# Spreading the context keys over the heads on GpSimd: one operation of 128x1232 or four of 128x308

## The chip, the cores and the metric

The kernel runs on the eight cores of one Trainium2 chip. Every core runs the same program on its own 128 of the 1024 tokens (2 sequences of 512 tokens), with nothing exchanged between the cores. The metric is the device time of the slowest core in microseconds. Before the change it is 342.67 us, the median of 3 runs (342.55 to 343.15).

## What is computed

Four transformer layers in a row on `x` of 2 x 512 tokens with 128 channels, 16 heads of 8 channels, each layer modulated by a conditioning vector, with a context of 77 tokens for the cross attentions. Cut to what matters:

```python
def cross(h, ctx, w_q, b_q, w_kv, b_kv):            # layers 0, 2 and 3; layer 1 keeps the 16 best keys only
    q = (h @ w_q + b_q).reshape(B, L, 16, 8)
    k, v = split((ctx @ w_kv + b_kv).reshape(B, 77, 2, 16, 8))
    scores = einsum('bqhd,bkhd->bhqk', q, k) / sqrt(8)
    return einsum('bhqk,bkhd->bqhd', softmax(scores), v)

x = layer0(x)   # self attention over 512 keys, cross attention, MLP with gelu
x = layer1(x)   # attention in windows of 64, top-16 cross attention, SwiGLU
x = layer2(x)   # self attention with rotary positions and a block mask, cross attention, MLP
x = layer3(x)   # cross attention alone
```

## The kernel before

Each core computes layers 0 and 1 for all 512 tokens of its sequence, in four streams of 128 tokens (`b` = 0 to 3), since the self attention of layer 2 needs every key; from there on it follows its own 128 tokens. The work is cut in pieces such as `("hT", (stage, b), 0)`, `("m", ...)` or `("kb", c)`. A planner in Python (`program`) gives each piece a time on each engine and so writes out one fixed order of pieces for each engine: PE_ORDER, DVE_ORDER, ACT_ORDER, POOL_ORDER and SP_ORDER. In the kernel each engine goes through its order and waits on semaphores that count finished pieces.

Scores of a cross attention are one product for several heads: the keys of the context are laid out as `KCB` (128 channels x 16 heads x 77 keys), in which a head's columns are zero outside of that head's 8 channels. Pool makes this in the piece `kb` (line 920): the keys `ctx_k` (128x77), repeated for the 16 heads, times the column of each head in `cols`, repeated for the 77 keys. There are four of them, one for each cross attention, in two buffers: `kb` 0 and 1 early, behind each other in POOL_ORDER, and `kb` 2 and 3 late, after the last readers of the first two. TensorE reads KCB in the piece `tk` (line 1554), after `wait_ge(s_blocks, c + 1)`.

What stands around them in Pool's order: early, `cn` (line 890), `kb` 0, `kb` 1, then `late_constants` (the mask, line 859), then `gate` 0 and 1 (lines 932 and 934: products of weight matrices of 128 or 512 columns with a gate row that VectorE makes in line 1392). Late, in the preparation of the self attention of layer 2: `("ha", (3, 3), 0)`, `kb` 2, `ln` of stream 2, `kb` 3, `ln` of stream 1. An `ln` on Pool is a power of the variance (`rstd`, line 870) and the normalized tokens `xhat` (line 874), which TensorE transposes (`hT`, `turn`, line 1402).

VectorE in the same stretches: early, the maxima of the score blocks (`mx`, line 1317), the values of the context (lines 1382 and 1385), and the piece `m`, four linked operations on 128x8 elements, each of which waits for the one before (lines 1207, 1208, 1210 and 1211: the maxima split in three bfloat16 parts); TensorE turns the result in `mT` (line 1402), and one such chain stands at 53 us and one at 62 us. Late, rotary positions and splitting of the queries and keys of layer 2 (lines 1307, 1310, 1313, 1190 to 1197), copies of what TensorE stacks from them (lines 1238 and 1243, from line 1462), and the gated MLP (`hb`, line 1368). TensorE's order there is `hT` of streams 2 and 1, `k`, `ks`, `v` of stream 2, `k` of stream 1, then the stacks. `keep_warm` (line 1418) puts a fixed number of products without use before a piece.

Of the kernel before, what the change touches and what calls it, by code (L numbers as in the profile page):

```python
# [6 lines left out]
ALU = mybir.AluOpType  # L7
# [11 lines left out]
P = 128  # L19
# [4 lines left out]
H, D = 16, 8  # L24
LC = 77
# [6 lines left out]
G, HG = 4, 4  # L32
# [489 lines left out]
def bias_row(u, which):  # L522

    s = u[0]
    i = GATE_OF.get((s, which))
    if i is None:
        return "cp0" if s == CROSS0 else "p3"
    return i if i in BIASED else None
# [13 lines left out]
def pixart_four_layers(nc, x_in, ctx_in, cmask_in, smask_in, w_in, wc_in, ada_in, raw_in, col_in, vrow_in,  # L542
                       row_in, ident_in, rope_in, out):
    with ExitStack() as stack:
        def sb(name, shape, dt=F32):
            return stack.enter_context(nc.sbuf_tensor(name, shape, dt))

        def sem(name):
            return stack.enter_context(nc.semaphore(name))
# [42 lines left out]
        ctx_k = sb("ctx_k", [P, NCTX, LC])  # L592
        KCB = sb("KCB", [P, 2, H, LC])
# [74 lines left out]
        s_blocks = sem("context_keys_spread")  # L668
# [72 lines left out]
        def unturned(b, n):  # L741

            return PQ_others[:, b - 1, n % PQ_SLOTS[b], :] if b else PQ[:, n % PQ_SLOTS[b], :]
# [14 lines left out]
        def col(name, i=0, n=1):  # L758
            at = COL_AT[name][0] + i
            return cols[:, at:at + n]  # L760
# [7 lines left out]
        def tokens_of(ap):  # L768
            return ap.rearrange("p b t -> p (b t)")
# [18 lines left out]
        def tiles_of(s, which):  # L788

            return TH if s == SELF2 and not which else TQ[s]  # L790
# [40 lines left out]
        @block.gpsimd  # L831
        def _(pool):
            chain = [0]

            def link(ins):

                chain[0] += 1
                ins.then_inc(s_pchain, 1)
                pool.wait_ge(s_pchain, chain[0])

            link(pool.memset(half_neg[:, :], -0.5))
            link(pool.memset(ones_row[:, :], 1.0))
            pool.memset(KS[QK_ROWS:ROWS, :, :].bitcast(F32), TWO_ONES).then_inc(s_ones, 1)
            pool.wait_ge(s_ones, 1)

            def constants():
                pool.wait_ge(s_cols, 16)

                for name, n, sign in (("k1", SLOTS, -1), ("kc0", 1, -1), ("kc1", 1, 1), ("kc3", 1, -1)):
                    pool.tensor_scalar(col(name, 0, n), col(name, 0, n), sign * SCALE, None, ALU.mult).then_inc(s_scaled, 1)  # L850

                pool.wait_ge(s_cm, 16)
                pool.tensor_scalar(cmask[:, :], cmask_u8[:, :], -1.0, NEG, ALU.add, ALU.mult).then_inc(s_const, 1)
                pool.wait_ge(s_const, 1)

            def late_constants():
                pool.wait_ge(s_late, 32)

                pool.tensor_scalar(mask_q[:, :], mask_u8[:, :], -1.0, NEG, ALU.add, ALU.mult).then_inc(s_cmask, 1)

            def do(x):
                if x == ("ln", BOTH, 0):
                    pool.wait_ge(variance.sem, variance[x])
                    pool.tensor_tensor(tokens_of(rstd), tokens_of(veps), half_neg[:, :], ALU.pow).then_inc(rstd_ready.sem, 1)
                    constants()
                elif x[0] == "ln":
                    (s, b), which = x[1:]
                    n = tiles_of(s, which)
                    pool.wait_ge(variance.sem, variance[x])
                    pool.tensor_tensor(rstd[:, b, 0:n], veps[:, b, 0:n], half_neg[:, 0:n], ALU.pow)\  # L870
                        .then_inc(rstd_ready.sem, 1)
                    pool.wait_ge(rstd_ready.sem, rstd_ready[x])
                    for t in range(n):
                        ins = pool.tensor_scalar(xhat[:, b, t, :], X[:, b * TH + t, :], mv[:, b, t, 0:1],  # L874
                                                 rstd[:, b, t:t + 1], ALU.subtract, ALU.mult)
                    ins.then_inc(normed.sem, 1)
                if x[0] == "keep":

                    u, n = x[1:]
                    b = u[1]  # L880
                    pool.wait_ge(taken_out.sem, taken_out[u, n, 3])
                    pool.wait_ge(emptied_by_scalar.sem, emptied_by_scalar[("tk", u, n)])
                    exps = unturned(b, n)[:, 0:4 * LC]
                    taken = left[:, b, n % 2].rearrange("p i k -> p (i k)")
                    link(pool.tensor_scalar(taken, taken, NEG, None, ALU.is_le))  # L885
                    pool.tensor_tensor(exps, exps, taken, ALU.mult).then_inc(top_kept.sem, 1)  # L886
                if x[0] == "cn":
                    for n in range(2):
                        pool.wait_ge(variance.sem, variance[("cn", n)])
                        pool.tensor_tensor(ctx_rstd[:, n:n + 1], ctx_veps[:, n:n + 1], half_neg[0:LC, 0:1], ALU.pow)\  # L890
                            .then_inc(rstd_ready.sem, 1)
                if x[0] == "onT" or (x[0] == "ha" and x[2] == 0):

                    (s, b), which = x[1], int(x[0] == "ha")
                    row = bias_row(x[1], which)
                    if row is not None:
                        if row in ("cp0", "p3"):
                            pool.wait_ge(s_vrows, 16)
                            at = VROW_AT[row][0]
                            row = vrows[:, at:at + C]  # L900
                        else:
                            pool.wait_ge(weighted.sem, weighted[row])
                            row = rowg[:, BIASED.index(row), :]
                        if s or which:
                            pool.wait_ge(normed.sem, normed[("ln", (s, b), which)])
                        else:
                            pool.wait_ge(s_normed, 1)
                        xs = X[:, b * TH:b * TH + TQ[s], :]
                        pool.tensor_tensor(xs, xs, row.unsqueeze(1).broadcast_to([P, TQ[s], C]), ALU.add)\
                            .then_inc(biased.sem, 1)  # L910
                if x[0] == "kb":

                    c = x[1]
                    if c == 0:
                        pool.wait_ge(emptied_by_scalar.sem, emptied_by_scalar[("ck",)])
                    for b in range(NS) if c > 1 else ():

                        s = (CROSS0, TOPK16)[c - 2]
                        pool.wait_ge(filled.sem, filled[("tk", (s, b), NBLOCKS[s] - 1)])
                    pool.tensor_tensor(KCB[:, c % 2, :, :], ctx_k[:, c, :].unsqueeze(1).broadcast_to([P, H, LC]),  # L920
                                       col("head", 0, H).unsqueeze(2).broadcast_to([P, H, LC]), ALU.mult)\
                        .then_inc(s_blocks, 1)
                if x == ("gate", 0):
                    late_constants()
                if x[0] == "gate":

                    pool.wait_ge(emptied_by_vector.sem, emptied_by_vector[x])
                    for i in range(x[1] * GATES_A_BANK, (x[1] + 1) * GATES_A_BANK):
                        n, at, g = GATED[i][2], RAW_AT[i][0], gate_row[:, i, :]
                        if i in BIASED:  # L930
                            o = ROW_AT["out"][0] + BIASED.index(i) * C
                            pool.tensor_tensor(rowg[:, BIASED.index(i), :], g, rows[:, o:o + C], ALU.mult)
                        m = Wg[:, at:at + n * C].rearrange("p (n c) -> p n c", n=n)
                        pool.tensor_tensor(m, m, g.unsqueeze(1).broadcast_to([P, n, C]), ALU.mult)\
                            .then_inc(weighted.sem, 1)
                    if x[1] == NGB - 1:
                        pool.wait_ge(weighted.sem, len(GATED))
                        pool.memset(VWIN[:, :, :], 1.0).then_inc(s_window, 1)

            for x in POOL_ORDER:  # L940
                do(x)
# [899 lines left out]
```

## Time and profile before

| | |
|---|---|
| median of 3 runs | 342.67 us (342.55 to 343.15) |
| the profiled execution's own time | 342.1 us |
| its span (slowest core, core 2) | 340.3 us |
| spans of the eight cores | 336.3 to 340.3 us |
| busy: TensorE, VectorE, ScalarE, Pool | 301.0, 213.8, 202.7, 101.0 us |

All times of rows are microseconds from the start of the span unless marked ns. PE is TensorE's matmul, PEld its weight load, DVE VectorE, ACT ScalarE, POOL GpSimd. In a timeline a row gives start, duration, engine, line, operation and tiles, and in brackets how long the engine had been idle and what ended that. An operation's duration counts from when it is issued, so time in which it is held is inside it. The granted clock of TensorE (PEclk) is given as a share of 2.4 GHz.

### The profile page before, as it was taken

How to read it: one execution, taken by the hardware profiler on the slowest of the kernel's cores; microseconds unless marked ns; L12 is line 12 of the kernel's file. 1: busy time of each engine (PE TensorE's matmuls, PEld its weight loads, DVE VectorE, ACT ScalarE, POOL GpSimd, SP SyncE). 2: the span in 40 equal slices, each digit the busy share in tenths (PEclk: the TensorE clock that was granted, in tenths of full speed). 3: DMA queues.
4: the chain of work that ended last, by engine and by line, in shares of the span. 5: the costliest groups of instructions: out<-in, count | busy, mean ns of one | idle time of the engine just before them, and what ended most of it. 6: DMA issues, size and time to landing. Idle time of an engine off the chain costs nothing.

```text
span 340.3 us, 8405 instructions; the slowest of 8 cores (336.3 to 340.3 us)
## 1 busy us (share of the span) xinstructions
PE 301.0 (88%) x3058; PEld 201.3 (59%) x3058; DVE 213.8 (63%) x848; ACT 202.7 (60%) x562; POOL 101.0 (30%) x147
## 2 busy tenths in 40 slices
PE   8599996999999988999988987949896899888886
PEld 3145554565676776788857664526695767634443
DVE  5749799738574415344586989997378877523132
ACT  5442483686878955697797764546652258426342
POOL 5000108902204007120415454477765100010220
PEclk9969798999999979899999999896999999999999
DMA  6897000000000000000000000000000000000000
GB/s 158 249 317 266 1 3 1 3 3 3 3 3 3 2 2 2 0 3 2 4 1 3 3 2 1 0 4 0 2 2 2 2 0 3 2 0 3 0 0 10
DMA packets 2891, 9.06 MB, mean 27 GB/s; under 512 B 597, under 2 KB 1826, under 8 KB 2466
## 3 DMA queue, kind: packets, MB, share of 16 engines
q1 hardware_dynamic: 2760, 8.48, 8.1%
q8 instruction: 25, 0.41, 0.5%
q14 instruction: 16, 0.13, 0.1%
q10 hardware_dynamic: 90, 0.04, 0.0%
HBM read 8.40 MB, written 0.07 MB: 25 GB/s over the span
## 4 chain that ended last, share of the span: by engine, by line
PE 58%; DVE 22%; ACT 9%; POOL 6%; issue 4%; DVEq 0%; POOLq 0%; ACTq 0%
PE bank L1402 12%; PE bank L1554 5%; PE bank L1418 5%; PE outputs L1698 5%; PE bank L1646 4%; PE bank L1454 4%; PE bank L1515 4%; PE bank L1594 3%; DVE left L1342 3%; POOL xhat L874 3%; ACT L956 3%; PE outputs L1713 3%; DVE left L1151 2%; DVE mmax L1317 2%; DVE top L1336 2%
## 5 line engine op out<-in xcount | busy, mean ns | idle before, releaser
L1418 PE MATMUL bank<-spread_out 128*128 128x512 bf16 (+13 forms) x238 | 59.4, 331 | 2.7 <-ACT context_then_hidden L1084 0.8
L870 POOL TENSOR_TENSOR rstd<-veps,half_neg 128x1 f32<-128x1 f32 x27 | 15.3, 565 | 141.9 <-DVE veps L1137 141.9
L1317 DVE TENSOR_REDUCE mmax<-bank 128x1 f32<-128x512 f32 x64 | 40.8, 684 | 17.3 <-PE bank L1515 17.2
L1324 DVE TENSOR_REDUCE shift<-bank 128x4 f32<-128x308 f32 (+2 forms) x56 | 28.2, 519 | 29.6 <-PE bank L1554 20.1
L1071 ACT ACTIVATE PQ_others<-bank,shift 128x77 f32<-128x77 f32 (+1 forms) x144 | 34.5, 336 | 12.8 <-DVE shift L1345 8.3
L972 ACT ACTIVATE PT<-bank 128x512 f32<-128x512 f32 x64 | 35.7, 605 | 10.4 <-PE bank L1646 10.2
L1418 PEld LDWEIGHTS bank<-spread_out 128*128 128x128 bf16 x238 | 23.8, 104 | 21.7 <-DVE mmax L1317 3.6
L1071 ACT ACTIVATE PQ<-bank,shift 128x77 f32<-128x77 f32 (+2 forms) x96 | 29.4, 404 | 9.4 <-DVE shift L1324 4.4
L974 ACT ACTIVATE PT<-bank 77x512 f32<-77x512 f32 (+2 forms) x44 | 26.4, 608 | 6.1 <-PE bank L1402 6.1
L1554 PE MATMUL bank<-KCB,QC 128*128 128x308 f32 x80 | 28.6, 465 | 0.3
L1220 DVE COPY PT<-bank 77x512 f32<-77x512 f32 (+2 forms) x28 | 19.1, 684 | 15.1 <-PE bank L1402 11.9
L1402 PE MATMUL bank<-ident,PQ_others 128*77 128x128 f32 (+1 forms) x144 | 23.4, 290 | 5.1 <-POOL PQ_others L886 5.0
L1402 PE MATMUL bank<-ident,xhat 128*128 128x128 f32 x50 | 14.7, 311 | 11.8 <-POOL xhat L874 8.9
L885 POOL TENSOR_SCALAR left<-left 128x308 f32<-128x308 f32 x16 | 15.7, 981 | 31.7 <-DVE left L1151 21.6
L1515 PE MATMUL bank<-KS,QS 96*128 96x512 bf16 x64 | 23.1, 415 | 1.4 <-ACT QS L1002 1.4
L1028 ACT ACTIVATE hT<-bank,M 128x128 f32<-128x128 f32 x23 | 10.7, 473 | 22.7 <-PE bank L1402 22.7
L1402 PEld LDWEIGHTS bank<-ident,PQ_others 128*77 128x77 f32 (+1 forms) x144 | 17.1, 144 | 9.8 <-POOL PQ_others L886 6.5
L1402 PE MATMUL bank<-ident,PQ 128*128 128x128 f32 (+2 forms) x144 | 22.1, 277 | 0.7 <-POOL PQ L886 0.7
L874 POOL TENSOR_SCALAR xhat<-X,mv,rstd 128x128 f32<-128x128 f32 x27 | 21.7, 804 | 2.8
L1646 PE MATMUL bank<-QS,KS 99*128 99x256 bf16 x128 | 21.3, 276 | 0.0
L1402 PEld LDWEIGHTS bank<-ident,PQ 128*128 128x128 f32 (+2 forms) x144 | 16.8, 140 | 6.6 <-ACT PQ L1071 1.8
L1698 PE MATMUL outputs<-PT,V 128*9 128x128 f32 x512 | 20.1, 278 | 0.6 <-ACT PT L972 0.6
(160 smaller groups left out, 591.5 us busy)
## 6 DMA issues: line engine op xcount, KB each, us to landing
W<-in_w SPq DMA_DIRECT2D x1, 1920.0 KB, 25.0
ada_then_heads<-in_ada SPq DMA_DIRECT2D x1, 1664.0 KB, 10.2
Wg<-in_raw SPq DMA_DIRECT2D x1, 1088.0 KB, 19.3
rows<-in_row SPq DMA_DIRECT2D x1, 896.0 KB, 16.9
context_then_hidden<-in_wc SPq DMA_DIRECT2D x1, 512.0 KB, 14.3
rope<-in_rope SPq DMA_DIRECT2D x1, 512.0 KB, 21.0
vrows<-in_vrow SPq DMA_DIRECT2D x1, 448.0 KB, 12.7
W<-in_w SPq DMA_DIRECT2D x1, 384.0 KB, 19.4
```

The lines of the kernel that those rows point to most:

```text
L874: ins = pool.tensor_scalar(xhat[:, b, t, :], X[:, b * TH + t, :], mv[:, b, t, 0:1], rstd[:, b, t:t + 1], ALU.subtract, ALU.mult)
L972: act.activation(to, frm, ACT.Exp, scale=SCALE).then_inc(ready_by_scalar.sem, 1)
L974: act.activation(to, frm, ACT.Copy).then_inc(ready_by_scalar.sem, 1)
L1071: ins = act.activation(unturned(b, n)[:, k], src[:, k], ACT.Exp, bias=shift[:, b, n % slots, i:i + 1], scale=1.0 if s == TOPK16 else -1.0)
L1317: dve.tensor_reduce(mmax[:, b, t, h:h + 1], src[:, :], AX, ALU.max).then_inc(empty, 1)
L1324: dve.tensor_reduce(shift[:, b, n % PQ_SLOTS[b], 0:CB[s]], src[:, 0:CB[s] * KEYS[s]].rearrange("p (i k) -> p i k", i=CB[s]), AX, ALU.min)\
L1402: return pe.matmul(to, frm, eye[0:n, 0:n], start=True, stop=True, is_transpose=True)
L1418: pe.matmul(to[:, 0:n], operands[:, 0:P], operands[:, 0:n], start=True, stop=True)
L1515: ins = pe.matmul(to[:, :], QS[0:QK_ROWS, h, at:at + P], KS[0:QK_ROWS, h // 2, :], start=True, stop=True)
L1554: ins = pe.matmul(blocks[:, t], QC[:, b, t * P:(t + 1) * P], KCB[:, c % 2, n * HI[s]:(n + 1) * HI[s], :], start=not masked, stop=True, ski ...
L1646: ins = pe.matmul(to[:, at].rearrange("p (h q) -> p h q", h=2), KS[0:ROWS, h // 2, kt * P:(kt + 1) * P], QS[0:ROWS, h:h + 2, b * SH:(b + 1 ...
L1698: ins = pe.matmul(dst, V1[:, kt, v], p[:, 0:n], start=kt == 0, stop=kt == T - 1)
```

## The change

The one product over 16 heads becomes a loop of four products over 4 heads each (`G` and `HG` are both 4). Each writes its own 308 columns of KCB; the last one raises the semaphore. Nothing else differs: the orders of the engines are the same.

```diff
-                    pool.tensor_tensor(KCB[:, c % 2, :, :], ctx_k[:, c, :].unsqueeze(1).broadcast_to([P, H, LC]),
-                                       col("head", 0, H).unsqueeze(2).broadcast_to([P, H, LC]), ALU.mult)\
-                        .then_inc(s_blocks, 1)
+                    for i in range(G):
+                        heads_ = slice(i * HG, (i + 1) * HG)
+                        ins = pool.tensor_tensor(KCB[:, c % 2, heads_, :], ctx_k[:, c, :].unsqueeze(1).broadcast_to([P, HG, LC]),
+                                                 col("head", i * HG, HG).unsqueeze(2).broadcast_to([P, HG, LC]), ALU.mult)
+                    ins.then_inc(s_blocks, 1)
```

## Rows read from the trace of the kernel before

**Rows 1.** The first line of the page.

```profile
span 340.3 us, 8405 instructions; the slowest of 8 cores (336.3 to 340.3 us)
```

**Rows 2.** Groups of Pool's instructions by line and form: busy us, mean ns.

```profile
L885 POOL TENSOR_SCALAR left<-left 128x308 f32<-128x308 f32 x16 | 15.7, 981 | 31.7 <-DVE left L1151 21.6 <-ACT PQ L1071 10.1
...
L886 POOL TENSOR_TENSOR PQ_others<-PQ_others,left 128x308 f32<-128x308 f32 x12 | 10.0, 835 | 1.0
...
L920 POOL TENSOR_TENSOR KCB<-ctx_k,cols 128x1232 f32<-128x1232 f32 x4 | 9.0, 2264 | 11.8 <-ACT ctx_k L1057 11.8
L934 POOL TENSOR_TENSOR Wg<-Wg,left 128x512 f32<-128x512 f32 x3 | 3.8, 1267 | 0.0
```

**Rows 3.** Timeline of all engines, 51 to 58 us.

```profile
51.73 4.48 POOL L920 TENSOR_TENSOR KCB<-ctx_k,cols 128x1232 f32<-128x1232 f32 x2 [11.80 <-ACT ctx_k L1057]
...
53.10 0.92 DVE L1207 TENSOR_SCALAR mparts<-mmax 128x8 bf16<-128x8 f32 x1
...
54.06 2.17 DVE L1208 SCALAR_TENSOR_TENSOR mres<-mmax,mparts 128x8 f32<-128x8 f32 x1
...
56.29 0.62 POOL L859 TENSOR_SCALAR mask_q<-mask_u 128x512 bf16<-128x512 uint8 x1
56.47 0.45 DVE L1211 TENSOR_TENSOR mparts<-mres,mparts 128x8 bf16<-128x8 f32 x1
...
57.07 0.22 PE L1402 MATMUL bank<-identb,mparts 128*24 128x128 bf16 x1 [2.58 <-DVE mparts L1211]
...
57.61 0.46 POOL L932 TENSOR_TENSOR rowg<-left,rows 128x128 f32<-128x128 f32 x1 [0.70 <-DVE left L1392]
```

**Rows 4.** Line 1208 over the span: duration min/median/max in ns.

```profile
L1208 DVE SCALAR_TENSOR_TENSOR mres<-mmax,mparts x8: 166/168/2173, 35.3 to 100.3; 128x8 f32<-128x8 f32 x8
```

**Rows 5.** Timeline of all engines, 57 to 66 us.

```profile
58.85 1.26 POOL L934 TENSOR_TENSOR Wg<-Wg,left 128x512 f32<-128x512 f32 x1
59.16 0.69 DVE L1317 TENSOR_REDUCE mmax<-bank 128x1 f32<-128x512 f32 x1 [0.44 <-PE bank L1515]
...
60.50 1.89 DVE L1317 TENSOR_REDUCE mmax<-bank 128x1 f32<-128x512 f32 x3 [0.65 <-PE bank L1515]
...
62.13 2.11 POOL L934 TENSOR_TENSOR Wg<-Wg,left 128x512 f32<-128x512 f32 x3
62.30 1.13 DVE L1207 TENSOR_SCALAR mparts<-mmax 128x8 bf16<-128x8 f32 x1
...
63.47 0.38 DVE L1208 SCALAR_TENSOR_TENSOR mres<-mmax,mparts 128x8 f32<-128x8 f32 x1
...
64.30 0.37 DVE L1211 TENSOR_TENSOR mparts<-mres,mparts 128x8 bf16<-128x8 f32 x1
...
65.33 0.23 PE L1402 MATMUL bank<-identb,mparts 128*24 128x128 bf16 x1 [0.75 <-DVE mmax L1317]
```

**Rows 6.** Stretches: length, busy PE, PEld, DVE, ACT, POOL, granted clock, DMA.

```profile
57.00:60.00 3.00, 2.93 (x25) 1.42 (x26) 2.41 (x4) 1.14 (x4) 2.39 (x4) 0.60 0.01 2
60.00:63.00 3.00, 3.00 (x31) 1.48 (x29) 2.50 (x4) 1.17 (x2) 3.00 (x7) 0.83 0.01 2
257.00:263.00 6.00, 3.75 (x34) 2.71 (x32) 5.72 (x19) 1.46 (x3) 3.23 (x3) 1.00 0.01 3
```

**Rows 7.** Timeline of all engines, 256 to 264 us.

```profile
256.52 2.27 POOL L920 TENSOR_TENSOR KCB<-ctx_k,cols 128x1232 f32<-128x1232 f32 x1
...
257.18 1.76 DVE L1313 TENSOR_TENSOR OG<-OG,left 128x128 f32<-128x128 f32 x1
...
260.39 0.33 PE L1402 MATMUL bank<-ident,xhat 128*128 128x128 f32 x1 [1.68 <-POOL xhat L874]
...
263.11 2.21 PE L1462 MATMUL bank<-parts,spread_out 128*96 128x128 bf16 x36 [0.69 <-DVE context_then_hidden L1368]
```

**Rows 8.** Timeline of Pool behind the gates; readers of KCB: duration in ns, first and last start.

```profile
78.03 0.57 POOL L870 TENSOR_TENSOR rstd<-veps,half_neg 128x1 f32<-128x1 f32 x1 [10.63 <-DVE veps L1137]
...
L1554 PE MATMUL bank<-KCB,QC x80: 421/423/721, 89.4 to 330.6; 128*128 128x308 f32 x80
```

## The prediction

> **What bounds the kernel now.** I read the page first. The profiled execution has a span of 340.3 us on its slowest core, and the eight cores lie between 336.3 and 340.3 us [rows 1]. Its own time is 342.1 us, so 1.8 us lie around the span, and it is 0.6 us below the median of 342.67 us. TensorE is busy for 88% of the span, but it is not always the one that decides: what matters here is who decides while Pool spreads keys.
>
> Next I read the rows of Pool. The spread is four operations in all, 2.264 us each [rows 2]: two back to back from 51.73 us, 4.48 us together [rows 3], and two in the preparation of the self attention of layer 2, the second of them at 256.52 us [rows 7]. The readers of their result start at 89.4 us for the first pair [rows 8], so nobody waits for the spread as such. If that were all, the change would cost Pool some time and move nothing.
>
> The timeline of VectorE beside it says otherwise. The chain that splits the maxima in three bfloat16 parts (m, four small linked operations) runs in about 0.17 us an operation when nothing disturbs it; the second has a median of 168 ns and a maximum of 2173 ns [rows 4]. That maximum stands beside the spread: the first operation is issued at 53.10, lasts 0.92 and ends at 54.02, where the first spread ends; the second is issued at 54.06, lasts 2.17 and ends at 56.23, where the second spread ends; the last is held until 56.92 by the mask conversion of 0.62 us from 56.29 [rows 3]. An operation of VectorE that touches SBUF on both sides stands still until the Pool operation in flight is over, and gets in at the next boundary between two Pool operations, also when Pool has the next one queued. The second chain, at 62.30, shows the same with shorter Pool operations: 1.13 us behind a product of 512 columns, then 0.38 us, as long again, and 0.37 us behind products of 128 columns [rows 5]. One step per Pool operation is the rule that these rows show. The Trainium skill agrees (SBUF — State Buffer, on the shared port pair): GpSimd and VectorE take one pair of SBUF ports in turn, whole instructions long.
>
> TensorE waits for that first chain: idle for 2.58 us until 57.07 [rows 3]. Behind it its granted clock is 0.60 over 57 to 60 us and 0.83 over 60 to 63 us, between its levels of 1.2 and 2.4 GHz, with TensorE busy throughout [rows 6]. VectorE then waits for TensorE twice, 0.44 and 0.65 us, before the second chain [rows 5].
>
> **The price of a piece.** A piece has 308 columns. Nearest rows: the in-place product of 308 columns lasts 835 ns and the product of 512 columns 1267 ns [rows 2]. The slope is 432/204 = 2.12 ns a column, the fixed part 835 - 652 = 183 ns. The spread has two broadcast inputs and is cheaper by column: (2264 - 183)/1232 = 1.69 ns. So a piece is 183 + 308 x 1.69 = 0.70 us by its own slope, at most 0.835 us by the other product. Two consecutive spreads take 4.48, not 4.53 us, so operations overlap by 0.04 us: start to start 0.665 us (0.795 at most). I take 0.70, since the operands are those of the spread. A whole spread goes from 2.26 to 4 x 0.665 + 0.04 = 2.70 us (3.22 at most), +0.44 (+0.96).
>
> The Trainium skill (GPSIMD Engine Reference, Performance versus the Vector engine) states about 2.6 cycles of 1.2 GHz an element for a product of two tensors, 2.17 ns. The spread's row contradicts it at 1.69 ns and the row decides; by the page a piece would be an estimated 0.85 us, and the sum would be that of the dear end below.
>
> **Term A, first chain.** Pieces end at 52.43, 53.10, 53.76, 54.43, 55.09 and 55.76. The first operation of m still cannot start before about 53.15, because copies of the context values run ahead of it. It ends at 53.8, the next three at 54.5, 55.1 and 55.8, each at a boundary. That is 1.13 us before 56.92. With pieces of 0.835 us the boundaries are 53.36, 54.16, 54.95 and 55.75: the same to 0.1 us. The mask conversion now comes behind the chain. **A = -1.1 us.**
>
> **Term B, the clock.** TensorE's idle stretch shrinks from 2.58 to 1.45 us. Elsewhere an idle stretch of 1.68 us (at 260.39) is followed by nothing: the clock reads 1.00 over 257 to 263 us [rows 6, 7]. So I expect the full clock behind the shorter one. TensorE then gets back up to 3 x 0.40 + 3 x 0.17 = 1.7 us of work, and VectorE's two waits for it, 1.09 us, go. **B = -1.1 us.**
>
> **Term C, second chain.** It then begins at 62.30 - 1.13 - 1.09 = 60.1 us. Pool's last piece ends at 57.1, the mask conversion at 57.7, where Pool had been idle for 0.70 us until 57.61 [rows 3]; its gate work is late by 0.1 us. At 60.1 it is at the end of a product of 512 columns (58.85 to 60.11, now 0.1 later), with short ones behind it until the next long one (62.13, now 62.2) [rows 5]. So the chain needs 0.1, then three steps of 0.41: 1.4 us in place of 2.37 (62.30 to 64.67). **C = -1.0 us.** TensorE can follow: 0.75 us of idle time before 65.33 [rows 5] and the 1.7 us of clock are there beside A, 3.6 us together.
>
> **Term D, layer 2.** Here the change works both ways. The second spread there held an addition of VectorE (two SBUF inputs, L1313) for 1.76 us from 257.18 [rows 7]. With pieces it goes in at the first boundary, 1.1 us earlier, but later steps of that chain meet pieces too, and about 0.55 us are left at its end. Against it, Pool is on the path itself: it makes xhat of stream 1 behind both spreads, now 0.88 us late, and TensorE stood idle 1.68 us for exactly that until 260.39. TensorE then stood idle 0.69 us until 263.11 for VectorE [rows 7], which the earlier VectorE repays. Net of both: +0.88 - 0.69 = +0.2 us on TensorE, -0.5 on VectorE, which reads TensorE's stacks next with some 0.4 us in hand. Between -0.3 and, with pieces of 0.835 us (1.92 us late), 1.92 - 0.69 - 0.4 = +0.8. **D = 0.**
>
> Elsewhere Pool's lateness costs nothing: after the gates it is idle 10.63 us until 78.03 [rows 8], and it rises there by 0.1 to 1.1 us. No wait is added, no DMA moved, and the count is raised by the last piece as before.
>
> Sum: -1.1 - 1.1 - 1.0 + 0 = -3.2 us. 342.67 - 3.2 = **339.5 us**.
>
> **Rivals.**
> 1. The clock falls all the same, since 1.45 us of idle time may do. B goes; the second chain starts at 61.2 and meets a product of 512 columns at its last step, so C falls to about 0. -1.1 to -1.2: **341.5 us**. For it: nothing in the trace shows what decides between 1.68 and 2.58 us of idle time. Chance 0.25.
> 2. Slower: Pool becomes the late one in layer 2. If a piece costs what the comparison of 308 columns costs, 0.981 us [rows 2], a spread lasts 3.8 us, xhat of stream 1 is 3.1 us late, and 3.1 - 0.69 - 0.4 = +2.0 us come in at 260.39; A shrinks to -0.4 and the clock falls as before: about +1.6, **344.3 us**. It decides from about 0.87 us a piece, if the clock is not kept. Against it: a comparison by one scalar is another code path than the product, whose row says 0.835. Chance 0.10.
> 3. No gain arrives: the first chain is shortened, but what is saved at 57 us is waited for later (for Pool's keeps, for other half-clock stretches), **342.6 us**. For it: the cores differ by 4 us though they do the same, so where the clock falls moves time by microseconds. Against it: TensorE has no gap from 57 to 63 us (2.93 and 3.00 of 3 us busy [rows 6]), so what it saves there it passes on. Chance 0.10.
>
> My own case has 0.55.
>
> **How the numbers follow.** The low end takes D at -0.3 and one half-clock stretch fewer elsewhere, 1.2 us: 338.0. The high end is the first rival with D at +0.8: 342.3, and I go to 342.5. My case alone reaches from 338.0 to 341.0. A measurement of this kernel can tell about 0.2% (0.7 us) from no change. Faster by more: 0.55 and 0.20 of the first rival; same: the rest of that and the third, 0.15; slower: 0.10.
>
> **What would show it.** Right: sixteen spread operations of about 0.70 us; the first m chain ends near 55.8; no row of it or of L1313 above 0.9 us; the clock 1.00 over 57 to 60; the second chain over near 61.5; TensorE's wait for xhat of stream 1 not shorter than before though VectorE is earlier. Wrong: pieces that run on while a VectorE operation stays held over several of them; a piece above 0.87 us; the clock at 0.60 again; or the chain early at 62 us and the end unmoved.

## The result and the profile after

The changed kernel takes 340.77 us (median of 4 runs, 340.41 to 340.82), the kernel before 342.61 us beside it; the ratio is 0.9943 with a 95% interval of 0.9926 to 0.9960. It is faster by 0.57%, or 1.8 us. The forecast was 339.5 us, a gain of 3.2 us. A repetition gave 340.79 us and 0.9942 (0.9919 to 0.9965). In some executions the cores of one half of the chip get a lower clock and the time is some per cent longer; all medians, ranges and ratios here leave these out.

The profiled execution took 340.76 us, with a span of 339.0 us on core 1. Lines move by two from line 922 on: L1207 is now L1209, L1402 is L1404. The first line of the page and its row of the granted clock in 40 slices, then the spread among the groups of Pool's instructions (busy us, mean ns):

```profile
span 339.0 us, 8417 instructions; the slowest of 8 cores (336.2 to 339.0 us)
...
PEclk9959799899999959999999999979998999999999
```

```profile
L922 POOL TENSOR_TENSOR KCB<-ctx_k,cols 128x308 f32<-128x308 f32 x16 | 10.8, 709 | 11.8 <-ACT ctx_k L1059 11.8
```

Twelve instructions more (8417 for 8405), and a piece of 709 ns. The timeline of core 1, the first chain and then the second, answers to [rows 3] and [rows 5]:

```profile
52.15 5.33 POOL L922 TENSOR_TENSOR KCB<-ctx_k,cols 128x308 f32<-128x308 f32 x8 [11.81 <-ACT ctx_k L1059]
...
53.53 0.68 DVE L1209 TENSOR_SCALAR mparts<-mmax 128x8 bf16<-128x8 f32 x1
54.23 0.62 DVE L1210 SCALAR_TENSOR_TENSOR mres<-mmax,mparts 128x8 f32<-128x8 f32 x1
...
54.89 0.63 DVE L1212 CAST mparts<-mres 128x8 bf16<-128x8 f32 x1
55.56 0.62 DVE L1213 TENSOR_TENSOR mparts<-mres,mparts 128x8 bf16<-128x8 f32 x1
...
56.32 0.22 PE L1404 MATMUL bank<-identb,mparts 128*24 128x128 bf16 x1 [1.41 <-DVE mparts L1213]
...
60.54 0.24 DVE L1209 TENSOR_SCALAR mparts<-mmax 128x8 bf16<-128x8 f32 x1
...
61.64 0.37 DVE L1213 TENSOR_TENSOR mparts<-mres,mparts 128x8 bf16<-128x8 f32 x1
...
63.86 0.23 PE L1404 MATMUL bank<-identb,mparts 128*24 128x128 bf16 x1
```

The four steps now last 0.62 to 0.68 us each: one per piece, and none is held over two. The times that follow are counted from the start of the first spread, since it starts at 51.73 us in one trace and at 52.15 in the other. The first chain ends after 4.03 us (5.19 before), the second begins after 8.39 (10.57) and ends after 9.86 (12.94), and the third turn of maxima on TensorE (the first turn behind the second chain) starts after 11.71 (13.60). VectorE is thus 3.08 us earlier and TensorE 1.89. Behind that VectorE waits longer for TensorE than before, 2.10 us in place of 0.98. Before and after:

```profile
66.85 0.69 DVE L1317 TENSOR_REDUCE mmax<-bank 128x1 f32<-128x512 f32 x1 [0.98 <-PE bank L1515]
...
65.32 0.69 DVE L1319 TENSOR_REDUCE mmax<-bank 128x1 f32<-128x512 f32 x1 [2.10 <-PE bank L1517]
```

Layer 2, the same core, answers to [rows 7]:

```profile
250.21 2.69 POOL L922 TENSOR_TENSOR KCB<-ctx_k,cols 128x308 f32<-128x308 f32 x4
...
254.28 2.81 POOL L922 TENSOR_TENSOR KCB<-ctx_k,cols 128x308 f32<-128x308 f32 x4
...
254.59 0.55 DVE L1315 TENSOR_TENSOR OG<-OG,left 128x128 f32<-128x128 f32 x1
...
255.98 0.52 DVE L1192 CAST parts<-OG 128x128 bf16<-128x128 f32 x1
...
256.54 0.69 DVE L1193 TENSOR_TENSOR OG<-OG,parts 128x128 f32<-128x128 f32 x1
...
258.68 0.33 PE L1404 MATMUL bank<-ident,xhat 128*128 128x128 f32 x1 [2.56 <-POOL xhat L874]
```

VectorE's addition is held to 0.55 us in place of 1.76, and TensorE waits 2.56 us for xhat in place of 1.68. The first mask product of layer 2 closes this stretch, at 275.55 us before and at 274.20 us after:

```profile
275.55 0.39 PE L1525 MATMUL bank<-mask_q,identb 128*128 128x512 bf16 x1 [0.19 <-DVE KS L1238]
```

```profile
274.20 0.39 PE L1527 MATMUL bank<-mask_q,identb 128*128 128x512 bf16 x1 [0.19 <-DVE KS L1240]
```

From the start of the third spread that is 275.55 - 252.86 = 22.69 us before and 274.20 - 250.21 = 23.99 us after: 1.30 us lost here. The granted clock of the stretches, after, answers to [rows 6] (length, busy PE, PEld, DVE, ACT, POOL, clock, DMA):

```profile
57.00:60.00 3.00, 3.00 (x26) 1.27 (x18) 2.83 (x6) 1.35 (x3) 2.84 (x6) 0.70 0.02 4
60.00:63.00 3.00, 3.00 (x39) 1.65 (x41) 2.90 (x8) 1.11 (x3) 3.00 (x7) 0.73 0.00 0
257.00:263.00 6.00, 4.32 (x37) 4.27 (x38) 4.80 (x20) 1.04 (x2) 1.52 (x3) 0.72 0.00 1
```

Two things to see. The clock fell at 57 us all the same, and it fell at a new place, behind the longer wait in layer 2.

The span closes: +0.42 us at the start of the first spread, -1.89 up to the third turn, -1.18 from there to the third spread, +1.30 to the first mask product, and +0.05 behind it (64.80 against 64.75) give -1.3, and the spans are 339.0 and 340.3. The two places where spreads stand account for -1.89 + 1.30 = -0.59 us of it. The -1.18 lies where no spread is made. The stretches of the slowest cores show where it is, before and then after:

```profile
200.00:252.80 52.80, 43.83 (x330) 29.80 (x331) 41.61 (x303) 27.79 (x83) 32.88 (x45) 0.90 0.01 1
```

```profile
200.00:250.20 50.20, 40.61 (x324) 27.43 (x325) 41.17 (x301) 26.66 (x81) 31.61 (x43) 0.97 0.00 1
```

Up to 200 us both have the same clocks (1.00, 0.93, 1.00 for the stretches to 100, 150 and 200 us). Behind it the kernel before was at 0.90 and the changed one at 0.97. This part differs from core to core by more than the change moves anything: from the third turn to the third spread the eight cores take 183.7 to 187.5 us before, the three slowest of them 187.4 to 187.5, and 185.8 to 186.4 us after.

### The profile page after: what moved, and what is told of

It is laid out like the page before. It is cut to its first block, busy times and chain, and to the rows that moved or that the text cites. A ratio compares the mean times of both kernels' runs of the same rounds, so it can differ in the third digit from the quotient of the medians.

```text
span 339.0 us, 8417 instructions; the slowest of 8 cores (336.2 to 339.0 us)
## 1 busy us (share of the span) xinstructions
PE 300.8 (89%) x3058; PEld 201.3 (59%) x3058; DVE 211.4 (62%) x848; ACT 202.7 (60%) x562; POOL 102.7 (30%) x159
## 4 chain that ended last, share of the span: by engine, by line
PE 58%; DVE 19%; POOL 10%; ACT 8%; issue 4%; POOLq 0%; ACTq 0%; DVEq 0%
PE bank L1404 12%; PE outputs L1700 5%; PE bank L1420 5%; PE bank L1648 5%; PE bank L1517 4%; PE bank L1556 4%; PE bank L1456 4%; POOL xhat L874 4%; DVE left L1344 3%; POOL rstd L870 3%; DVE left L1153 2%; PE outputs L1715 2%; ACT L958 2%; PE bank L1596 2%; DVE top L1338 2%
## 5 line engine op out<-in xcount | busy, mean ns | idle before, releaser
L974 ACT ACTIVATE PT<-bank 128x512 f32<-128x512 f32 x64 | 35.6, 605 | 10.5 <-PE bank L1648 10.1
L1556 PE MATMUL bank<-KCB,QC 128*128 128x308 f32 x80 | 27.0, 443 | 0.6 <-ACT QC L1049 0.4
L1404 PE MATMUL bank<-ident,PQ_others 128*77 128x128 f32 (+1 forms) x144 | 22.6, 282 | 5.5 <-POOL PQ_others L886 5.4
L1404 PE MATMUL bank<-ident,xhat 128*128 128x128 f32 x50 | 14.4, 305 | 12.6 <-POOL xhat L874 9.7
L1517 PE MATMUL bank<-KS,QS 96*128 96x512 bf16 x64 | 23.8, 425 | 1.4 <-ACT QS L1004 1.4
L1404 PE MATMUL bank<-ident,PQ 128*128 128x128 f32 (+2 forms) x144 | 22.1, 277 | 0.7 <-POOL PQ L886 0.7
L1404 PEld LDWEIGHTS bank<-ident,PQ_others 128*77 128x77 f32 (+1 forms) x144 | 16.3, 138 | 10.5 <-POOL PQ_others L886 7.6
L1404 PEld LDWEIGHTS bank<-ident,PQ 128*128 128x128 f32 (+2 forms) x144 | 16.7, 140 | 6.6 <-ACT PQ L1073 1.8
```

The lines of the kernel that those rows point to most:

```text
L974: act.activation(to, frm, ACT.Exp, scale=SCALE).then_inc(ready_by_scalar.sem, 1)
L1404: return pe.matmul(to, frm, eye[0:n, 0:n], start=True, stop=True, is_transpose=True)
L1517: ins = pe.matmul(to[:, :], QS[0:QK_ROWS, h, at:at + P], KS[0:QK_ROWS, h // 2, :], start=True, stop=True)
L1556: ins = pe.matmul(blocks[:, t], QC[:, b, t * P:(t + 1) * P], KCB[:, c % 2, n * HI[s]:(n + 1) * HI[s], :], start=not masked, stop=True, ski ...
```

## The experiments

The diffs are cut to the lines that matter.

**Which pair does what.** Two kernels cut only one pair. The number of pieces is made a value, and a piece covers `H // pieces` heads:

```diff
-                    for i in range(G):
+                    pieces = G if c < 2 else 1
+                    for i in range(pieces):
```

and in the second kernel:

```diff
+                    pieces = G if c >= 2 else 1
```

> Only the first two spreads are cut in four pieces, the two of layer 2 stay whole. My theory: the change gains some 3 us up to layer 2 and loses 1.3 us there, because Pool reaches xhat of stream 1 0.9 us later and TensorE then stands idle 2.56 us in place of 1.68 and finds a halved clock behind it. So this kernel keeps the gain and drops the loss: 339.5 us, from the start of the third spread to the first mask product of layer 2 22.7 us as in the kernel before (24.0 in the changed one), and the clock 1.00 there. Rival (the pieces in layer 2 cost nothing, the halved stretch there is chance): 340.8 us like the changed kernel.

339.51 us, ratio 0.9936 (0.9923 to 0.9948). From the third spread to the first mask product 22.69 us (core 2: 249.95 to 272.64), as before the change.

> Only the two spreads of layer 2 are cut in four pieces, the first two stay whole. My theory: 1.3 us slower than the kernel before, 343.9 us, with TensorE idle 2.56 us for xhat of stream 1 and 24.0 us from the start of the third spread to the first mask product; the maxima chain at 53 us is held 2.2 us as before. Rival (no loss in layer 2): 342.6 us.

343.79 us, ratio 1.0063 (1.0049 to 1.0077): slower than the kernel before. TensorE's row on the slowest core:

```profile
261.93 0.33 PE L1406 MATMUL bank<-ident,xhat 128*128 128x128 f32 x1 [2.63 <-POOL xhat L874]
```

and behind it the clock reads 0.57:

```profile
263.00:267.00 4.00, 4.00 (x44) 4.00 (x43) 3.04 (x12) 0.61 (x2) 0.00 (x0) 0.57 0.00 0
```

Here the start of the third spread (253.46) and the first mask product (277.45) are 23.99 us apart, to the hundredth as in the changed kernel. Seven of the eight cores need 23.99 to 24.02 us. Core 1 has the same late xhat, keeps the full clock behind it, and needs 22.37 us (249.05 to 271.42):

```profile
257.53 0.33 PE L1406 MATMUL bank<-ident,xhat 128*128 128x128 f32 x1 [2.62 <-POOL xhat L874]
...
258.00:262.00 4.00, 4.00 (x61) 3.96 (x61) 3.86 (x15) 1.99 (x4) 0.00 (x0) 1.00 0.00 0
```

So one half of the change is a gain and the other half a loss. As the first of these kernels and the changed one had run on different chips, with ratios whose intervals overlap, both ran again on one chip:

> The changed kernel once more, beside the kernel with only the first pair cut, on one chip: the two had been measured on different chips (340.77 and 339.51 us, but ratios of 0.9943 and 0.9936 to the kernel before). Theory (pieces in layer 2 cost 1.3 us): this one 1.0 to 1.5 us above the other. Rival (the loss in layer 2 is made up by the half-clock stretches that follow from it): within 0.4 us of it.

> The kernel with only the first pair cut, once more, beside the changed kernel. Theory: a ratio near 0.993 to the kernel before and 1.0 to 1.5 us below the changed kernel. Rival: within 0.4 us of it.

340.79 and 339.59 us, ratios 0.9942 (0.9919 to 0.9965) and 0.9906 (0.9880 to 0.9931): 1.2 us apart, as the theory says, though the intervals still touch.

**What the clock costs.** The kernel with only the first pair cut has, on different cores of one execution, both outcomes behind the same idle stretch. Core 3, then core 2:

```profile
57.00:60.00 3.00, 3.00 (x35) 1.28 (x27) 3.00 (x6) 1.29 (x3) 2.84 (x6) 1.00 0.02 4
60.00:63.00 3.00, 2.78 (x55) 1.78 (x59) 2.90 (x7) 2.64 (x6) 3.00 (x7) 1.00 0.00 0
```

```profile
57.00:60.00 3.00, 3.00 (x18) 1.36 (x11) 2.57 (x6) 1.12 (x3) 2.84 (x6) 0.62 0.02 4
60.00:63.00 3.00, 3.00 (x44) 1.69 (x42) 2.90 (x8) 1.28 (x3) 3.00 (x7) 0.81 0.00 0
```

From the first spread to the third turn core 3 needs 10.53 us (52.09 to 62.62) and core 2 11.76 (51.92 to 63.68). The half clock costs 1.23 us there. It does not set the device time alone: in that execution core 3 has a span of 334.3 us and core 2 one of 337.4, but cores 0 and 1, which met the fall too (11.71 and 11.76 us), have 333.8 and 334.0. From the third turn to the third spread the cores take 183.1 to 186.6 us, and no run here shows why. To take the fall away on every core, products without use, five and six of 512 columns, were put into TensorE's two idle stretches:

```diff
+FILL["mT", (SELF0, 0), 1] = FILL.get(("mT", (SELF0, 0), 1), 0) + 5 * S
+FILL["hT", (SELF2, 1), 0] += 6 * S
```

> The changed kernel with products without use put where TensorE stands idle: 5 of 512 columns before the turn of the maxima (idle 1.41 us there) and 6 more before the transpose of stream 1 in layer 2 (idle 2.56 us). If the clock behind the idle stretches is what costs: the granted clock is 1.00 over 57 to 63 us and over 257 to 263 us, and 340.8 - 1.0 (first place) - 0.5 (second place) = 339.3 us. If the idle stretches cost only by their own length: 340.8 us or a little more, whatever the clock shows.

339.75 us (11 runs, 338.82 to 342.65), ratio 0.9950 (0.9928 to 0.9973). The slowest core:

```profile
57.00:60.00 3.00, 3.00 (x31) 1.34 (x30) 3.00 (x6) 1.64 (x4) 2.83 (x7) 1.00 0.02 4
60.00:63.00 3.00, 2.82 (x46) 1.62 (x44) 2.90 (x8) 2.21 (x5) 3.00 (x6) 1.00 0.00 0
257.00:263.00 6.00, 6.00 (x90) 5.94 (x90) 5.71 (x20) 2.51 (x5) 0.23 (x1) 1.00 0.01 3
```

```profile
247.79 2.68 POOL L924 TENSOR_TENSOR KCB<-ctx_k,cols 128x308 f32<-128x308 f32 x4
...
256.26 0.33 PE L1406 MATMUL bank<-ident,xhat 128*128 128x128 f32 x1 [1.28 <-POOL xhat L876]
```

The clock is 1.00 in both places, and the stretch of layer 2 takes 270.16 - 247.79 = 22.37 us: 1.62 less than in the changed kernel and 0.32 less than before the change, with the same pieces and the same late Pool. The 22.37 us are those of core 1 above, which had no filling. So Pool's lateness alone costs nothing; the halved clock behind it costs 1.6 us. The third turn comes 10.5 us after the first spread on all cores. The device time does not follow: its ratio is that of the changed kernel (0.9943) within the intervals, with a wider scatter, so what both places gained was lost again. In that execution the clock falls in other places (three of the eight cores, the slowest among them, fall to the half level near 298 us and need 3.1 us more behind the first mask product than the other five).

**Taking Pool off the path in layer 2.** Both late spreads go behind the norms, in pieces as they were:

```diff
+POOL_ORDER = [x for x in POOL_ORDER if x not in (("kb", 2), ("kb", 3))]
+at = POOL_ORDER.index(("ln", (SELF2, 3), 0)) + 1
+POOL_ORDER[at:at] = [("kb", 2), ("kb", 3)]
...
+                    if c == 2:
+                        pool.wait_ge(filled.sem, filled[("tk", (SELF2, 0), 0)])
```

> The changed kernel with the two spreads of layer 2 moved in Pool's order from between the norms to behind them, with a wait for the first scores of layer 2, so that they meet neither VectorE's splitting nor the xhat of stream 1. My theory: TensorE's wait of 2.56 us for xhat of stream 1 goes nearly, no VectorE operation is held near 255 us, and from the first norm there to the first mask product some 2.5 us are saved against the changed kernel: 338.2 us. Rival (only the lateness of 0.9 us and the clock behind it come back, as without pieces): 339.5 us. Rival (VectorE sets the pace there anyway): 340.8 us.

337.74 us, ratio 0.9882 (0.9868 to 0.9896). All that TensorE still waits for between 245 and 270 us (us in total, times, longest):

```profile
PE bank L1409 <- POOL xhat L877: 0.9, 1, 0.9
PE bank L1469 <- DVE context_then_hidden L1375: 0.7, 1, 0.7
PE bank L1495 <- ACT hT L1035: 0.4, 1, 0.4
```

The wait of 2.56 us is gone, and the addition that was held for 1.76 us lasts 0.32.

**Whole or in pieces, once they stand elsewhere.** The early pair is moved too, behind the gate products, once whole and once in pieces:

```diff
+POOL_ORDER = [x for x in POOL_ORDER if x not in (("kb", 0), ("kb", 1))]
+at = POOL_ORDER.index(("gate", NGB - 1)) + 1
+POOL_ORDER[at:at] = [("kb", 0), ("kb", 1)]
```

The whole version also takes the loop over the pieces out again:

```diff
-                    for i in range(G):
+                    pool.tensor_tensor(KCB[:, c % 2, :, :], ctx_k[:, c, :].unsqueeze(1).broadcast_to([P, H, LC]),
```

> The spreads stay whole (no pieces at all) and move in Pool's order: the first two behind the gate products, the two of layer 2 behind the first scores of layer 2. My theory (what costs is that a whole spread holds VectorE's maxima chain, and Pool's lateness in layer 2): the chain at 53 us runs in 0.8 us, TensorE's wait of 2.58 us before the turn goes, the halved clock behind it too, and 2 us are gained beyond the kernel that moves only the late pair and cuts the early one: 335.7 us. Rival (behind the first chain TensorE's own work is the limit): 337.7 us, as there. Rival (pieces are needed all the same, since the moved spreads hold another chain): above 339 us, with a row of 2 us on VectorE between 62 and 70 us.

> As the kernel with both pairs moved, but with the spreads in four pieces each. Theory: once they are moved they stand beside no chain of VectorE, so pieces change nothing but Pool's time: within 0.3 us of that kernel. Rival (pieces are what helps, wherever the spread stands): over 1 us faster than it.

336.84 us (0.9843, 0.9825 to 0.9861) and 336.35 us (0.9830, 0.9805 to 0.9854): 0.5 us apart and the same within the intervals, so once both pairs are moved, pieces make no difference that can be measured. But the 335.7 us expected was missed by 1.1 us. The slowest core of the whole version:

```profile
53.40 0.16 DVE L1215 TENSOR_SCALAR mparts<-mmax 128x8 bf16<-128x8 f32 x1
53.60 0.17 DVE L1216 SCALAR_TENSOR_TENSOR mres<-mmax,mparts 128x8 f32<-128x8 f32 x1
...
59.49 1.20 DVE L1218 CAST mparts<-mres 128x8 bf16<-128x8 f32 x1
...
61.75 0.23 PE L1410 MATMUL bank<-identb,mparts 128*24 128x128 bf16 x1 [0.88 <-DVE mmax L1325]
```

The first chain is free, 0.17 us a step. The gate products have moved up into its place, and the second chain now meets one of 512 columns: its cast is held for 1.20 us and TensorE waits 0.88.

**Smaller pieces.** Eight pieces of 128x154 for the first pair, the second whole:

```diff
-                    pieces = G if c < 2 else 1
+                    pieces = 8 if c < 2 else 1
```

> The first two spreads in eight pieces of 128x154, those of layer 2 whole. A piece costs 183 + 154 x 1.69 = 0.44 us, 0.40 us start to start, so both last 6.5 us. Theory (one step of VectorE's chain per Pool operation): the four steps end 1.0 us earlier than with four pieces, TensorE stands idle 0.4 us in place of 1.41, the clock is 1.00 behind it on all cores: 338.3 us, against 339.5 with four pieces. Rival (the longer Pool work makes the gate products late and takes it back): 339.5 us or more.

337.82 us (335.44 to 338.85), ratio 0.9866 (0.9837 to 0.9895). A piece takes 439 ns, and the chain runs in steps of 0.36 us:

```profile
53.66 0.29 DVE L1211 TENSOR_SCALAR mparts<-mmax 128x8 bf16<-128x8 f32 x1
...
54.78 0.36 DVE L1215 TENSOR_TENSOR mparts<-mres,mparts 128x8 bf16<-128x8 f32 x1
...
55.29 0.22 PE L1406 MATMUL bank<-identb,mparts 128*24 128x128 bf16 x1 [0.24 <-DVE mparts L1215]
```

TensorE's idle stretch is down to 0.24 us, and no core of that execution has the half clock behind it. On core 5 the third turn comes 9.20 us after the first spread (52.28 to 61.48).

**The two measures together.** Eight pieces for the first pair and the second pair whole and moved:

```diff
-                    for i in range(G):
+                    pieces = 8 if c < 2 else 1
+                    for i in range(pieces):
```

> The two measures together: the first two spreads in eight pieces each where they stand, the two of layer 2 whole and moved behind the first scores of layer 2. If the gains are of two places and add up: the 337.8 us of the eight pieces less the 1.5 us that moving the late pair was worth there beyond whole spreads: 336.3 us, no half-clock stretch at 57 or at 259 us on any core. Rival (half-clock stretches elsewhere take it back): 337.5 us.

336.06 us, ratio 0.9812 (0.9784 to 0.9840): the same within the intervals as with both pairs moved. All three are faster than the kernel before and the changed one.

**Who is held by what.** Pool writes zeros in place of the first two spreads, and reads nothing. (The output of the cross attentions of layers 0 and 1 is left out by that.)

```diff
+                    if c < 2:
+                        if c:
+                            pool.wait_ge(s_blocks, 1)
+                        pool.memset(KCB[:, :, :, :], 0.0).then_inc(s_blocks, 1)
```

> In place of the first two spreads Pool writes zeros over both buffers of KCB, twice, 2464 columns each, some 2.3 us each: the output of layer 0's and layer 1's cross attention is left out by that. Pool reads nothing here. If any Pool operation holds VectorE: the chain of the maxima ends near 56.3 us as with whole spreads. If only a Pool operation that reads SBUF does: its four steps take 0.17 us each and end near 53.9 us, and TensorE's wait of 2.58 us before the turn is gone.

Neither case came: the chain still ended at 56.4 us, but only its first and third steps were held (0.78 and 1.97 us), those with one input. The step with two SBUF inputs fell on the boundary between both writings. A second kernel has two writings that follow without a gap, so that this step falls inside one:

```diff
-                        pool.memset(KCB[:, :, :, :], 0.0).then_inc(s_blocks, 1)
+                            pool.memset(KCB[:, 1, :, :], 0.0).then_inc(s_blocks, 1)
+                        else:
+                            pool.memset(KCB[:, :, :, :], 0.0)
+                            pool.memset(PQ[:, :, :], 0.0).then_inc(s_blocks, 1)
```

> In place of the first two spreads Pool writes zeros, first over both buffers of KCB (2464 columns), directly behind it over a tile of 2048 columns, with no wait between them, then over one buffer of KCB again; the cross attentions of layers 0 and 1 are left out by that. The second step of the maxima chain, an operation with two SBUF inputs, is then issued at 53.98 us in the middle of Pool's writing. If VectorE's operations with two SBUF inputs are held by any Pool operation: that step lasts some 1.8 us. If they are held only by Pool operations that read SBUF: 0.17 us, and the cast behind it (one input, held 1.97 us beside Pool's writing in the run before) is the one that is held.

```profile
51.23 2.15 POOL L925 MEMSET KCB<- 128x2464 f32 x1 [11.79 <-ACT ctx_k L1069]
...
52.62 0.78 DVE L1219 TENSOR_SCALAR mparts<-mmax 128x8 bf16<-128x8 f32 x1
53.32 1.83 POOL L926 MEMSET PQ<- 128x2048 f32 x1
...
53.44 0.17 DVE L1220 SCALAR_TENSOR_TENSOR mres<-mmax,mparts 128x8 f32<-128x8 f32 x1
...
53.64 1.53 DVE L1222 CAST mparts<-mres 128x8 bf16<-128x8 f32 x1
```

The operation with two SBUF inputs runs in 0.17 us in the middle of Pool's writing; the cast behind it, with one input, stands until the writing ends at 55.15. The step before both, with one input, was held for 0.78 us until the first writing ended. The Trainium skill (SBUF — State Buffer, Who interferes with whom) says that an operation of VectorE with two SBUF inputs is shut out only by a GpSimd operation that reads SBUF, and one in a two-port mode by any. The trace agrees with the first half at 0.17 us. It fits the second at 0.78 and 1.53 us, if those two steps ran in such a mode, which no row shows.

## Why the prediction was right or wrong

**The price of a piece** was right: 0.70 us forecast, 0.709 measured, 5.33 us for eight (5.36). The slope of the spread's own row holds for its pieces, and the 835 ns of the other product was not its price.

**A**, the first chain, was right: -1.13 forecast, -1.16 measured (5.19 to 4.03), by the mechanism named, one step per Pool operation. With eight pieces it shrank again as that rule says. Only its wording, every operation of VectorE with SBUF on both sides beside any operation of Pool, was too wide: beside Pool's pure writing the step with two SBUF inputs ran in 0.17 us.

**C**, the second chain, was right in size: 1.4 us long forecast, 1.47 measured (60.54 to 62.01). It also began as early as forecast (8.39 us after the spread against a forecast of 60.08 - 51.73 = 8.35), though the clock had fallen: TensorE had by then filled the blocks that VectorE waited for, and the wait shrank from 0.65 to 0.17 us.

**B**, the clock, is the first step that failed. An idle stretch of 1.41 us was followed by a halved clock on the slowest core and on seven of the eight. The first rival had said so, with 341.5 us, but it was wrong about what would be lost. VectorE was 3.08 us earlier all the same, because its two waits (0.44 and 0.65 us before) were down to 0.17: the block product that starts at 57.35 us still ran at the full clock, in 0.39 us, where the one at 58.52 us took 0.61 before. After and before:

```profile
57.35 0.39 PE L1517 MATMUL bank<-KS,QS 96*128 96x512 bf16 x1
```

```profile
58.52 0.61 PE L1515 MATMUL bank<-KS,QS 96*128 96x512 bf16 x1
```

TensorE, at a lower clock from then on, kept only 1.89, and VectorE gave the rest back in its longer wait. So B's 1.1 us, worked out as VectorE's two waits, came without the clock that was to bring it, and the "TensorE can follow" of term C is what the clock took. The step "an idle stretch of 1.68 us elsewhere is followed by nothing, so 1.45 will be too" took one row for a rule. In the changed kernel core 4 kept the full clock behind the same idle time:

```profile
57.00:60.00 3.00, 3.00 (x43) 1.69 (x46) 2.93 (x6) 1.49 (x4) 3.00 (x7) 1.00 0.01 2
```

There the third turn comes 10.55 us after the first spread, 3.05 us earlier than before: that is the forecast of A, B and C together, 3.2 us, on the one core where B held. The fall costs a core 1.2 us at the third turn (10.53 against 11.76).

**D**, layer 2, is the second step that failed: 0 forecast, at most +0.8, and +1.30 measured. The dependencies were right: 0.88 us of lateness at TensorE, VectorE's help against it, and the net of both would have been -0.3, as the filled kernel shows with 22.37 us. What was left out is the clock behind the longer wait, which I had reckoned with at 57 us and not here: behind 1.68 us it stayed at 1.00 on all eight cores before, and behind 2.56 to 2.64 us it fell on all eight of the changed kernel and on seven of eight of the kernel with only the late pair cut. It cost 1.6 us.

**Elsewhere** I had forecast nothing, and the slowest core was 1.18 us quicker between the third turn and the third spread, with the granted clock at 0.97 for 0.90 between 200 us and the third spread. No run here shows whether the change had a part in that: four cores took less for this part before (183.7 to 184.8 us) than any core of the changed kernel, and the three slowest took more than any. The cause stays open.

In sum, the first place gave 1.89 us of the 3.2 forecast and layer 2 took 1.30 where nothing was forecast. The two leave 0.6 us; the rest of the gain of 1.8 us comes from a part of the kernel that the prediction left out and from the scatter between executions. That the time came out as near to 339.5 us as it did is in part luck.

**The rivals.** The slower one named the right engine in layer 2, Pool as the late one, and the kernel with only those pieces is 0.63% slower than before. But its mechanism, lateness that adds its own length from 0.87 us a piece on, is not what happened: at 0.709 us a piece the lateness cost nothing by itself, and the clock behind it did. The third, no gain, fell: the kernel with the first pair alone is faster than the kernel before in two measurements. Part of what VectorE saved was waited for later all the same, 1.1 us of it behind the second chain.

## What to carry to other kernels

A long Pool operation can hold VectorE until it ends, and cutting it in pieces lets VectorE in once per piece. Before cutting, list what stands behind it on Pool's own queue: where that is on the path, the cut can be a loss, as it was in layer 2. Moving the early pair away from VectorE's chain gave more than cutting it in four (0.9830 against 0.9882) and the same within the intervals as cutting it in eight (0.9812). Moving the late pair gained where cutting it lost. Price a wait of TensorE with the clock behind it, on all cores: here a wait 0.9 us longer cost 1.3 us, and all of that was the clock. A time that is the maximum of eight cores says little about a change of 1 us. The same stretch between two instructions, read on every core, tells it clearly: 22.68 to 22.70 us on the eight cores before, 23.99 to 24.00 after.

## What the runs showed of the hardware

A waiting operation of VectorE got in at every boundary of Pool's queue, also when the next Pool operation stands ready: in the changed kernel four steps in a row each lasted one piece (0.62 to 0.68 us), and the eight pieces between them still took 5.33 us (5.36 by their forecast), so it cost Pool next to nothing.

Which operation is held depends on Pool's as well: beside pure writing, 0.17 us for a step with two SBUF inputs and 1.53 for a cast with one.

The spread's product on Pool, with one input repeated along the inner axis, costs 1.69 ns a column (439, 709 and 2264 ns for 154, 308 and 1232 columns). The in-place products cost 2.12 (835 and 1267 ns for 308 and 512). That the repeated input makes the difference is not shown.

The same idle stretch of 1.4 us of TensorE was followed by the full clock on some cores and by half of it on others, in one execution of one kernel. In two executions of the changed kernel, one core of eight and seven cores of eight kept the full clock. Behind 2.6 us in layer 2 one core of eight kept it in the kernel with only the late pair cut. How long TensorE is idle does not decide alone.
